# Two attention layers that make their own projections: norm, projection, split, store and load two batches ahead, inside the attention block

## What was changed

- `project_block` goes. `attend_block` now also holds the norm, the projections, the split, the store to DRAM and the load of the stacks. Batches 0 and 1 are fed ahead of the first score; batch n + 2 is fed while batch n is attended (keys and turned rows in group 0, queries and values in group 1), and batch n + 3 is normed.
- Layer 1's keys and values stay beside the scatter, in `keys_block`, which keeps that part of `project_block`. Layer 1's gather of the experts' rows moves into `attend_block` too, three batches ahead.
- The split and its first cast move to GpSimd (VectorE for the keys of batches 0 and 1): four operations of 128x512 for each of q and k. The masks are made batch by batch on GpSimd, and the output bias is added batch by batch.
- The norm's root is now exp(-0.5 ln(v)) on ScalarE with one Newton step on VectorE, in place of sqrt and a reciprocal.
- The weights' columns are put in another order on the host, so that the parts lie in DRAM by batch and channel, with the heads of one channel side by side: one store per kind and batch in place of two, and loads whose runs are 8 heads x 256 tokens (4096 bytes) in place of 256 tokens (512 bytes).
- The output projection of batch n - 1 moves from group 2 to group 3; the first and the last three batches are unrolled.

```diff
+def store_parts(eng, parts_dram, w, n, parts, stored):
+    dst = parts_dram[w, bass.ds(n, 1)].rearrange("n a c p s -> p (n a c) s")
+    eng.dma_start(dst, parts.rearrange("p a c s -> p (a c) s")).then_inc(stored, 16)
+
+def load_stack(eng, stack, j, parts_dram, w, n, loaded):
+    for r, part in enumerate((STACK_Q, STACK_K)[w]):
+        src = parts_dram[w, bass.ds(n, 1), part].rearrange("n c (d h) s -> d (n c) (h s)", h=HPC)
+        eng.dma_start(stack[r * DK:(r + 1) * DK, j].rearrange("d (c h) s -> d c (h s)", h=HPC), src).then_inc(loaded, 16)
...
-def attend_block(nc, m, layer, W, shut, parts_dram, stacks, vals, fill):
+def attend_block(nc, m, layer, W, parts_dram, vals, fill, x=None, ctxT=None, masks=None, ye=None):
+    KINDS = (1, 0) if ctxT is not None else (0,)
...
+        FEED, NORM = 2, 3
...
+        def split(eng, f, w):
+            j, at = f % 2, KINDS.index(w)
+            whole, r, pt = full[:, j, at], rest[:, at], parts[:, j, at]
+            eng.wait_ge(taken[w], f + 1)
+            if f >= 2:
+                eng.wait_ge(parts_stored[j], 16 * len(KINDS) * (f // 2))
+            eng.tensor_copy(pt[:, 0], whole)
+            eng.drain()
+            eng.tensor_tensor(r, whole, pt[:, 0], ALU.subtract)
+            eng.drain()
+            eng.tensor_copy(pt[:, 1], r)
+            eng.drain()
+            eng.tensor_tensor(pt[:, 2], r, pt[:, 1], ALU.subtract).then_inc(parts_ready[w], 1)
...
+            for f in range(B):                                   # SyncE
+                j = f % 2
+                if ctxT is not None and 2 <= f + 1 < B:
+                    load_context(f + 1)
+                for w in KINDS:
+                    sp.wait_ge(parts_ready[w], f + 1)
+                    store_parts(sp, parts_dram, w, f, parts[:, j, KINDS.index(w)], parts_stored[j])
+                if f >= FEED:
+                    sp.wait_ge(scoredT, (f + 1) * H)
+                    if 1 not in KINDS:
+                        load_stack(sp, ks, j, parts_dram, 1, f, stacks_loaded[j])
+                sp.wait_ge(parts_stored[j], 16 * len(KINDS) * (f // 2 + 1))
+                for w in KINDS:
+                    load_stack(sp, stacks[w], j, parts_dram, w, f, stacks_loaded[j])
...
+            for n in range(B):                                   # GpSimd
+                f = n + FEED
+                if ye is not None and normed_ahead(n):
+                    gather(n + NORM)
+                if n + 1 < B:
+                    values(n + 1)
+                if ye is not None and normed_ahead(n):
+                    landed(n + NORM)
+                if fed(n):
+                    for w in KINDS:
+                        split(pool, f, w)
+                    if causal:
+                        close(f)
+                    join_bias(f)
+                clear_rows(n)
...
                 for g in range(NG):                              # VectorE, one batch
...
+                    for u in range(NU):
+                        if more:
+                            reduce(after(at), u)
+                        if g == 1 and ye is not None and normed_ahead(n):
+                            combine(f, u)
+                        if g == 2 and normed_ahead(n) and u < TPB:
+                            moments(f, jf, u)
+                        if g == 3 and u == 1 and not first:
+                            residual(n - 1)
...
+                    if g == 2 and normed_ahead(n):
+                        spreads(jf)
+                    if g == 3 and normed_ahead(n):
+                        normalize_rows(f, jf)
...
+                        if g == 0 and x0 == 1 and fed(n) and 1 in KINDS:      # ScalarE, between the exps
+                            take_whole(f, j, 1)
+                        if g == 0 and x0 == 3 and fed(n):
+                            take_turned(f, j)
+                        if g == 1 and x0 == 1 and fed(n):
+                            take_whole(f, j, 0)
+                        if g == 1 and x0 == 3 and fed(n) and ctxT is not None:
+                            take_values(f)
+                        if g == 2 and x0 == 1 and not first:
+                            take_all(n - 1)
+                        if g == 3 and x0 == 1 and normed_ahead(n):
+                            root(n + NORM, 1 - j)
...
+            def feed(n, j, r, slot):                             # TensorE; feed(.., (g, 0)) before scoreT 0, (g, 1) before scoreT 3
+                f = n + FEED
+                first = isinstance(n, int) and n == 0
+                if slot == (0, 0):
+                    if not first:
+                        pe.wait_ge(out_taken, n)
+                    if ctxT is not None:
+                        make_keys(f, j, r + 1)
+                elif slot == (0, 1):
+                    if ctxT is not None:
+                        pe.wait_ge(taken[1], f + 1)
+                    turn_rows(f, j)
+                elif slot == (1, 0):
+                    make_queries(f, j)
+                elif slot == (1, 1) and ctxT is not None:
+                    pe.wait_ge(taken[0], f + 1)
+                    make_values(f, j)
...
-            project_block(nc, m, 0, W[0], parts[0], q_from=(a["x"], None), kv_from=a["ctxT"], vals=vals, stacks=(qs, ks), masks=(a["mask"], a["maskT"], shut))
-            attend_block(nc, m, 0, W[0], shut, parts[0], (qs, ks), vals, (xe0, xe1))
+            attend_block(nc, m, 0, W[0], parts[0], vals, (xe0, xe1), x=a["x"], ctxT=a["ctxT"], masks=(a["mask"], a["maskT"]))
...
-                project_block(nc, m, 1, W[1], parts[1], kv_from=a["ctxT"], vals=vals, scatter=(hall, xe0))
+                keys_block(nc, m, W[1], parts[1], a["ctxT"], vals, (hall, xe0))
             experts0_block(nc, m, a, xe0, ye0)
-            project_block(nc, m, 1, W[1], parts[1], q_from=(None, ye0), stacks=(qs, ks))
-            attend_block(nc, m, 1, W[1], None, parts[1], (qs, ks), vals, ())
+            attend_block(nc, m, 1, W[1], parts[1], vals, (), ye=ye0)
```

More of the change, by code:

```diff
@@ L154, in before, with keys_block @@
     return n + 1
[L157 to L169, removed]
+def keys_block(nc, m, W, parts_dram, ctxT, vals, scatter):
     ctx = ExitStack()
@@ L186, in project_block @@
-        biased = "bq" in W
-        wq, wk, wv = (sb(n, [P, DC, D]) for n in ("wq", "wk", "wv"))
-        bqk = sb("bqk", [P, 2, DC])
+        wk, wv = sb("wk", [P, DC, D]), sb("wv", [P, DC, D])
+        bk = sb("bk", [P, DC])
         bvb = sb("bvb", [P, D])
         cst = sb("cst", [P, 2, DC, S])
[L191 to L212, removed]
@@ L255, in pair @@
+            sp.dma_start(bvb[:], W["bv"].partition_broadcast(P)).then_inc(w_loaded, 16)
+            load_context(0, 1)
             def pair(i, more):
                 for j in range(2):
[L257 to L264, removed]
@@ L275, in _ @@
         def _(pool):
[L276 to L318, removed]
-                pool.wait_ge(back_loaded[B - 1], 16 * 2 * TPB)
-                pool.sem_inc(rows_here, 1)
+            rows, to = scatter
@@ new lines, in _ @@
+            for c in range(2):
+                for t in range(NT):
+                    if c * NT + t >= 2:
+                        pool.wait_ge(slots_filled[t % 2], 16 * ((c * NT + t) // 2))
+                    pool.indirect_dma_start(to, bass.IndirectOffsetOnAxis(ap=m["slot"][:, c, t:t + 1], axis=0),
+                                            rows[:, t, :], None, bounds_check=to.shape[0] - 1,
+                                            oob_is_err=False).then_inc(slots_filled[t % 2], 16)
@@ L505, in _ @@
[L505 to L518 removed]
+            primed(pe, *k_made, *v_made)
@@ new lines, in _ @@
+            pe.wait_ge(w_loaded, weights)
+            with pe.Fori(0, B // 2) as i:
+                for j in range(2):
+                    pe.wait_ge(ctx_loaded[j], 16 * (i + 1))
+                    pe.wait_ge(k_taken[j], before(i))
+                    for dh in range(DC):
+                        for c in range(DC):
+                            last = pe.matmul(ps[:, KB + j, dh * S:(dh + 1) * S], wk[:, c, dh * P:(dh + 1) * P], cst[:, j, c, :],
+                                             start=c == 0, stop=c == DC - 1)
+                    last.then_inc(k_made[j], 1)
+                    pe.wait_ge(v_taken[j], before(i))
+                    for t in range(TPB):
+                        for c in range(DC):
+                            last = pe.matmul(ps[:, VB + j, t * D:(t + 1) * D], cst[:, j, c, t * P:(t + 1) * P], wv[:, c, :],
+                                             start=c == 0, stop=c == DC - 1)
+                    last.then_inc(v_made[j], 1)
@@ new lines, in attend_block @@
+        parts = sb("cut", [P, 2, len(KINDS), PARTS, DC, S], BF16)
+        if ctxT is not None:
+            wk, wv = sb("wk", [P, DC, D]), sb("wv", [P, DC, D])
+            cst = sb("cst", [P, 2, DC, S])
+        if ye is not None:
+            back = sb("back", [P, B, TPB, 2, D])
+        if fill:
+            zeros = sb("zeros", [P, 2048])
```

(187 more changed lines are left out.)

504 lines of the change are left out of this document (210 added, 294 removed).

## The computation

```python
def _layernorm(x, axis=-1, eps=1e-05):
    m = jnp.mean(x, axis=axis, keepdims=True)
    v = jnp.var(x, axis=axis, keepdims=True)
    return (x - m) / jnp.sqrt(v + eps)

def _L0_xattn_ref(query, key, value, attention_mask, Wq, Wk, Wv, Wout, b_out, is_causal):
    q = (query @ Wq.T).reshape(B, q_len, H, dk).transpose(0, 2, 1, 3)
    k = (key @ Wk.T).reshape(B, k_len, H, dk).transpose(0, 2, 1, 3)
    v = (value @ Wv.T).reshape(B, k_len, H, dk).transpose(0, 2, 1, 3)
    scores = jnp.einsum('bhqd,bhkd->bhqk', q, k) / jnp.sqrt(jnp.float32(dk))
    scores = jnp.where(causal, NEG_INF, scores)
    scores = jnp.where(attention_mask[:, None, :, :], NEG_INF, scores)
    attn = jax.nn.softmax(scores, axis=-1)
    ...
    return out @ Wout.T + b_out

x = x + _L0_xattn_ref(_layernorm(x), ctx_1024, ctx_1024, mask, ...)   # causal, no bias on q, k, v
x = x + _L0_ffn_ref(_layernorm(x), ...)                               # 16 experts, 2 per token
x = x + _L1_xattn_ref(_layernorm(x), ctx_1024, ctx_1024, ...)         # not causal, biases on q, k, v
x = x + _L1_ffn_ref(_layernorm(x), ...)                               # 7 routed experts and a shared one
```

## Baseline

| | us |
|---|---|
| median of 3 runs | 1462.51 |
| the profiled execution's own time | 1466.45 |
| its span, first to last instruction | 1464.4 |
| layer-0 projection block, first VectorE instruction | 6.56 |
| layer-0 attention, first score to last output projection | 102.52 to 302.85 |
| layer-1 query projection, first VectorE instruction | 630.24 |
| layer-1 attention, first score to last output projection | 706.57 to 889.07 |
| TensorE busy over the span | 1177.1 (80%) |
| VectorE, ScalarE, GpSimd busy | 776.3 (53%), 597.6 (41%), 273.2 (19%) |

### Its profile

How to read it: one execution, slowest core, us unless ns; L and a number is a source line. 1 busy time by engine, 2 the same in 40 slices (tenths; PEclk the granted TensorE clock), 3 DMA queues, 4 the chain that set the end, 5 groups by cost and what they waited for, 6 DMA issues and landing times. The chain is left out here.

```text
span 1464.4 us, 27194 instructions
## 1 busy us (share of the span) xinstructions
PE 1177.1 (80%) x8532; PEld 1010.8 (69%) x8532; DVE 776.3 (53%) x1673; ACT 597.6 (41%) x1195; POOL 273.2 (19%) x307
## 2 busy tenths in 40 slices
PE   5557888973629999926488885699999999999997
PEld 4435666762528888814244454599999999999997
DVE  5946565734502222247567775555555555555556
ACT  3324565630202222213367772244444444444432
POOL 5813000011511111162300001250000000000062
PEclk9777999965959999966699995699999999999999
DMA  5286776301659999735776732112233223223132
GB/s 158 86 160 136 153 121 134 86 2 54 197 218 327 320 330 333 268 99 127 91 76 71 70 43 94 58 63 74 66 108 96 84 87 96 86 85 97 52 88 87
DMA packets 134477, 182.23 MB, mean 124 GB/s; under 512 B 12772, under 2 KB 110622, under 8 KB 128145
## 3 DMA queue, kind: packets, MB, share of 16 engines
q1 hardware_dynamic: 115280, 137.34, 37.8%
q0 software_dynamic: 12608, 40.99, 8.2%
q10 hardware_dynamic: 6528, 3.15, 1.7%
HBM read 134.43 MB, written 47.72 MB: 124 GB/s over the span
## 5 line engine op out<-in xcount | busy, mean ns | idle before, releaser
L1774 PE MATMUL e_ps<-xT_e,wp_e 128*128 128x384 f32 (+1 forms) x1344 | 245.1, 331 | 4.0 <-DVE wp_e L1648 4.0
L1774 PEld LDWEIGHTS e_ps<-xT_e,wp_e 128*128 128x128 f32 x1344 | 221.7, 188 | 5.4 <-issue 4.1
L694 DVE TENSOR_REDUCE top<-att_ps 128x2 f32<-128x512 f32 (+1 forms) x224 | 149.4, 689 | 98.3 <-PE att_ps L828 57.3
L802 ACT ACTIVATE probs<-att_ps 128x384 f32<-128x384 f32 (+1 forms) x256 | 133.3, 543 | 73.7 <-PE att_ps L857 46.2
L1704 DVE TENSOR_TENSOR hid_e<-act_a_e,e_ps 128x256 f32<-128x256 f32 (+2 forms) x176 | 87.0, 494 | 115.5 <-ACT act_a_e L1606 106.8
L1606 ACT ACTIVATE act_a_e<-e_ps 128x256 f32<-128x256 f32 (+2 forms) x176 | 77.8, 442 | 159.5 <-PE e_ps L1774 158.7
L826 PE MATMUL att_ps<-ks,qs 96*128 96x256 bf16 (+1 forms) x512 | 107.9, 278 | 40.9 <-DVEq L523 21.1
L1791 PE MATMUL e_ps<-wp_e,hidp_e 128*128 128x256 f32 (+1 forms) x1008 | 138.3, 281 | 2.9 <-DVE xres L1664 1.2
L1706 DVE TENSOR_TENSOR hidp_e<-hid_e,hidp_e 128x256 fp32r<-128x256 f32 (+2 forms) x176 | 87.7, 498 | 95.5 <-ACT hidp_e L1610 95.5
L1610 ACT ACTIVATE hidp_e<-hid_e 128x256 fp32r<-128x256 f32 (+2 forms) x176 | 83.8, 476 | 126.7 <-DVE hid_e L1704 124.9
L1791 PEld LDWEIGHTS e_ps<-wp_e,hidp_e 128*128 128x128 f32 (+1 forms) x1008 | 130.5, 183 | 4.9 <-issue 4.1
(11 more groups left out here) (209 smaller groups left out, 1914.5 us busy)
## 6 DMA issues: line engine op xcount, KB each, us to landing
w_e<-in_W SPq DMA_DIRECT2D x48, 1024.0 KB, 7.5
w_e<-in_W SPq DMA_DIRECT2D x57, 384.0 KB, 3.0
qs<-parts SPq DMA_DIRECT2D x84, 128.0 KB, 5.1
ks<-parts SPq DMA_DIRECT2D x84, 128.0 KB, 9.1
parts<-cut SPq DMA_DIRECT2D x32, 192.0 KB, 2.4
rows<-zeros POOLq DMA_DIRECT2D x8, 768.0 KB, 8.1
x_e<-rows SPq DMA_DIRECT2D x48, 128.0 KB, 6.6
done<-y_e POOLq DMA_DIRECT2D x48, 128.0 KB, 6.4
```

Of the source, the lines that this page charges most:

```text
L694: dve.tensor_reduce(top[:, at[3] % 2, qt, x:x + heads], src, AX.X, ALU.max).then_inc(reduced, 1)
L802: act.activation(probs[:, g % 2, x, 0:WIDE], ps[:, TB + x % RING, 0:WIDE], ACT.Exp, scale=DK ** -0.5).then_inc(exped, 1)
L1774: last = pe.matmul(ps[:, bank + u % 2, 0:n], weights(lot, c, pw)[:, (b * DC + d) * P:(b * DC + d + 1) * P], xT[:, px, d, t0:t0 + n], start ...
```

## Expected

The prediction took a serial block ahead of each attention, with TensorE idle, as the bound. It summed 100 - 36 - 18 - 8 = 38 us gained, 1462 - 38 = 1424, and predicted 1422 us, range 1385 to 1455.

## Timing with the edit

The edit cost 1.4% of the run time.

The changed kernel is slower: 1481.27 us (median of 9 runs, 1469.38 to 1485.61) against 1460.28 us before (10 runs, 1457.03 to 1464.27). The ratio is 1.0135, 95% interval 1.0108 to 1.0162, about 20 us more. The profiled execution has a span of 1487.7 us, 23.3 more than before; its own time, 1489.5 us, lies 8 us above the median, so stage times read from its trace differ from those of the other kernels by some microseconds more than the medians do.

The account below looks back on a forecast made before the run.

Parts of the forecast that it names:

- The time gained ahead of the attentions, 100 us: Before the first scores: layer 0's 60 us earlier, near 42 us; layer 1's 40 us earlier, about 35 us from block's start.
- About 6 us: Layer 0's attention, TensorE the limit: a fed batch adds three passes of 1.9 us and a turn of 0.6; 36 us for six.
- 8 us for GpSimd beside VectorE: Both attentions: GpSimd, now busier, slows VectorE, whose row maxima pass in short dependent steps; 8 us charged.
- the way to the slower side: Both attentions: short VectorE steps wait for GpSimd, some 2 us more in each of 64 groups, giving 1475 us; slower: 0.06.
- some 4 us a batch: Layer 1's attention: gathers joined, norms and copies added to VectorE and ScalarE, some 4 us a batch.
- 18 us for layer 1: Layer 1's attention: 2.5 us of TensorE plus some 4 us a batch on VectorE and ScalarE chains, 18 us in all.
- chains that alternate with TensorE: Layer 1's attention: VectorE and ScalarE work, some 4 us a batch, lies on chains taking turns with TensorE; within the 18 us.

## Review

### Why the prediction was wrong

Forecast were 1422 us, 38 us faster (the sum of its terms gives 1424); measured were 1481 us, 1.35% slower (ratio 1.0135, interval 1.0108 to 1.0162).

**The main cause.** While a batch is attended, feeding another (its norm, projections, split, store and load) makes TensorE wait about 2 us at two places, and behind these waits the trace shows it granted 1.2 GHz of 2.4 for a few microseconds. The first wait is made by ScalarE: the new root, exp(-0.5 ln v), loads two tables of 1.28 us each in the middle of a group's exps, and TensorE waits 2.4 us for them. The second is made by GpSimd: while it runs a two-input operation of the split or the mask, VectorE's tiny subtraction for the row maxima takes 1.94 us in layer 0 and 0.7 to 1.1 in layer 1 in place of 0.17, and TensorE waits 2.1 us for it in layer 0. (In layer 1 it waits up to 2.7 us there, of which 1.6 to 2.0 stay without GpSimd's work.) With Ln replaced by Copy, which brought no table load of its own, and nothing else changed, the kernel took 1450.8 us, 27 us less than the changed one (here and below by the ratios to the kernel before, which was timed beside each). With the split, the mask and the bias left out on GpSimd from batch 2 on, it took 1452.5 us, 24 us less. Each alone turns the loss into a small gain over the kernel before (ratios 0.995 and 0.997). With both it took 1419.4 us (ratio 0.9715), 61 us less. That the clock is a part of this was shown by adding work: with 16 transposes that nobody reads ahead of each of these waits, 42 us of TensorE's time in all, the kernel got 23 us faster (1454.1 us), and the mean clock of the two attentions rose from 0.89 and 0.85 to 0.97 and 0.96.

The terms of the forecast, one by one:

- **The time gained ahead of the attentions, 100 us: nearly right.** The first score of layer 0 was put at 42 us and came at 47.7, held up by the landing of the query stack (a TensorE wait of 6.5 us). Layer 1 needed 44 us from its stage's start in place of the forecast 35. Gained were 54.8 + 32.1 = 87 us.
- **"About 6 us" of TensorE work for a fed batch of layer 0, 36 us in all: the right kind, and by itself too much.** That TensorE is the limit there fits what was measured: it is busy 216.5 of 258.3 us, and with one of four matmuls left in each pass from batch 3 on, the attention was 44 us shorter (10 of them a wait for the row maxima that went too). Yet without the table loads and GpSimd's work that attention took 211.2 us against 198.4 before, only 13 us more for all six fed batches. Inside it the waits that the kernel before had are nearly gone (8.5 us for loaded stacks and 11.7 for row maxima, now 0.9 and 2.2), and the clock is 0.98 in place of 0.91. That this made room for the added work is argued; no run shows what shortened these waits.
- **8 us for GpSimd beside VectorE: the mechanism was right, the size was a third.** It was seen in the trace of before, where a split subtraction took 2.45 us beside GpSimd and 0.69 alone, and the way to the slower side named the right place, the short steps of the row maxima. What was missed is that one such step hit in a batch of layer 0 stops TensorE for 2 us, with the clock lower behind it. Measured alone: 24 us.
- **The new root was not in the sum at all.** This is the step that failed. The forecast counted copies on ScalarE in "some 4 us a batch" of layer 1, but gave Ln and Exp no term, neither their two activations of 0.2 us nor a table load. In the trace after, each of the 16 Lns and each of the 16 Exps has its own table load, 32 loads of 1283 ns. Measured alone: 27 us, where the forecast had nothing. The page ScalarE: Activation LUTs of the Trainium skill, in its section on table sets, says that ln followed by exp needs one load, because one set has both. This trace does not agree: here every pair has two, and the measurement decides.
- **The clock was not in the sum either.** Durations at full clock were added up (1.9 us a pass); in the trace after, a pass in the stretch behind a wait took 2.77 us.
- **18 us for layer 1: too little even without the two waits.** With both edits layer 1's attention still took 203.2 us against 178.7. With the join of the gathered rows and their norm left out on VectorE as well, it took 181.3: 22 us hang on VectorE there, for some 19 us of its work. Half of that step was in the forecast ("chains that alternate with TensorE").
- **The way to the slower side, 1475 us, ended near the measured time by luck, with half of the cause.** It put everything on GpSimd, and its terms do not give its time: 2 us in each of 64 groups are 128 us. Measured, 10 of the 64 groups were hit.

With Ln replaced and GpSimd's work left out the kernel lands at 1419 us, near the forecast 1422. That is a cancelling of terms (13 in place of 36 in layer 0, 24 in place of 18 in layer 1), not a proof of the sum. What stays open is how the loss splits between wait and clock: the edits took both away together, and the 23 us of the added transposes are what the clock gave back less what the transposes themselves cost. Why the two edits together gave 61 us, more than 27 + 24, was not followed either.

### What to carry to other kernels

When work is moved from a serial stage into a stage whose engines take turns, cost it by what it does to the turns, not by its busy time: list every operation that comes to stand between two steps of the chain, with its table load, and every operation on GpSimd that runs beside VectorE's short steps. Here a wait of 2 us on TensorE cost more than 2 us, because the clock was lower behind it; look at the granted clock in windows of one or two microseconds behind each wait. A function with another table, used once a batch among exps, was paid twice here, once to switch and once to switch back; 16 such pairs were worth 27 us, more than the whole loss.

### What the runs showed of the hardware

- Work that nobody reads can make a kernel faster: 352 transposes ahead of 22 waits took 42 us of TensorE's time and gave 23 us of the kernel's, with the granted clock of the attentions going from 0.89 and 0.85 to 0.97 and 0.96.
- Each pair of Ln and Exp brought two table loads. The listing of the two lines in the kernel after (count, duration in ns as shortest, median and longest, then the first and the last start in us):

```profile
L780 ACT ACT_TABLE_LOAD  x16: 1283/1283/1283, 6.4 to 835.0; - x16
...
L782 ACT ACT_TABLE_LOAD  x16: 1283/1283/1283, 15.8 to 836.5; - x16
```

- A VectorE subtraction with two inputs in SBUF, 8 elements per partition, lasted up to 1.94 us beside a GpSimd addition of 2.12 us; its median is 0.17. The page GPSIMD Engine Reference of the Trainium skill, in its section 8, says that GpSimd shares its SBUF interfaces with VectorE and contends with its instructions of two SBUF inputs or in a 2-port perf mode. This trace agrees as to two inputs: the subtraction ended within 0.02 us of the addition.
- Instructions of one input were held up too. In the kernel before, a cast of 128x512 took 2.24 us beside GpSimd's mask additions and 0.43 when they were over (timeline, VectorE):

```profile
51.01 2.24 DVE L374 CAST cut<-rest 128x512 bf16<-128x512 f32 x1
...
69.99 0.43 DVE L374 CAST cut<-rest 128x512 bf16<-128x512 f32 x1
```
